# Query and key weights loaded in quarters, their product summed quarter by quarter, and the edge ranges read elsewhere: the opening of a two-layer graph kernel

## The chip, the cores and the metric

The kernel runs on one core of a Trainium2 chip. The metric is the device time of one execution in microseconds (us), less is better. TensorE is called PE here, VectorE DVE, ScalarE ACT, GpSimd POOL; SP is the engine that issues most of the DMA transfers. PSUM is the memory that PE writes its products to.

## The reference, cut to what matters

Two layers over 1024 nodes with 512 features and 16384 edges; the change touches the opening of the first, from the inputs to the table of edges.

```python
def _L0_gnn_ref(x, edge_index, Wq, bq, Wk, bk, Wv, bv):
    q = x @ Wq + bq
    k = x @ Wk + bk
    v = x @ Wv + bv
    adj = jnp.zeros((N, N)).at[edge_index[0], edge_index[1]].set(1.0)
    a = q @ k.T / jnp.sqrt(q.shape[-1])
    a = a * adj + (1.0 - adj) * NEG
    return jax.nn.softmax(a, axis=-1) @ v

xn = _layernorm(x)
x = x + _L0_gnn_ref(xn, edge_index, ...) + _L0_mix_ref(xn[None], ...)[0]
x = x + _L0_ffn_ref(_layernorm(x)[None], ...)[0]
...
```

## The kernel before, in words

All engines run one program each, written out by hand in the order in which it is to happen; semaphores tie them together. PE writes to four PSUM slots in turn, in the order of the list that `job_table` makes (`BEFORE_COUNTS`, then for each tile t the job `counts` and the jobs of `BETWEEN[t]`). `begin(name, i)` on PE waits until the job that had the slot before has been copied out by DVE or ACT, and `need` waits until an operand has been.

**The opening.** SP issues its loads in one queue: the edge list, `wqT` and `wkT` (1 MB each, the transposed query and key weights), the input `x` in four pieces of two row tiles, `winT`, then biases and further weights. DVE turns the edge list into ranges: edges are sorted by destination, so for each of the 8 destination tiles there is a first column of edges, an end and a running offset. They are 8 x 3 integers in SBUF (`bnd_i`), made with two small products on PE (jobs `bounds` and `before`). Every engine that later loops over edges needs them in its registers: `read_bounds(t)` reads the three numbers of tile t, one `value_load` each, and `bounds_made` says that they are there. PE reads all eight tiles inside job `M`, DVE four of them right after it has made them and four after the keys' maximum (line 1397), ACT in three places.

**The work on the input.** DVE takes mean and variance of the 8 row tiles (`x_stats`, lines 1316 and 1317) in two halves, ACT the root (line 861) and the normalised rows `XN` (line 864). The scores q k^T are computed as xn M xn^T with M = Wq Wk^T / sqrt(512): job `M` (two slots, i = 0 and 1, two blocks of 128 rows each) sums over four quarters k of the weights' inner dimension. M is split into a rounded part `MR` (ACT, line 868) and a rest `ML` (DVE, line 1348). Job `wqk` is a small product of `winT`; `xT0` turns `XN` (PE, line 2006), and ACT and DVE split the result into `X0R` (line 877) and `X0L` (line 1360). DVE also makes `wcol`, four sums of products of the query weights with a bias (line 1340), which ACT needs (line 874) before `X0R`. Then come, on PE, `b0`, `kq` and `q0` (24 products each of three for every k, from `parts`), `qtr`, `ekt`, a second `q0`, `kx` and `qsT`.

**The counts.** For each destination tile PE sums products of one-hot rows; DVE makes these rows (`onehots`, lines 1420 and 1422) in a ring of 4 buffers, four outside the loop and the others inside a loop whose bounds come from the registers. After the loop for tile t DVE does the copying out for the jobs of `BETWEEN[t-1]` (`V0L`, line 1365, and `X`, line 1378).

`W_ROUND` tells which load into a weight slot a reader waits for; `load_weight` counts each load into `w_loaded`.

Of the kernel before, what the change touches and what calls it, by code (L numbers as in the profile page):

```python
# [24 lines left out]
D = 512  # L25
E = 16384
P = 128
TT = N // P
# [14 lines left out]
GC = 4  # L43
# [172 lines left out]
for _s in range(WSLOTS):  # L216
    _names = [n for n, s in WEIGHTS if s == _s]
    for _i, _n in enumerate(_names):
        W_ROUND[_n], W_BEFORE[_n] = _i + 1, _names[_i - 1] if _i else None


def build(nc, a, out):
# [5 lines left out]
    with ctx:  # L228
# [3 lines left out]
        def sem(name):  # L232
            return ctx.enter_context(nc.semaphore(name))
# [140 lines left out]
        for l in range(L):  # L374
# [52 lines left out]
            sem(n) for n in ("psum_full", "dve_evacuated", "act_evacuated", "xT_evacuated"))  # L427
        w_loaded = [sem(f"w_loaded{s}") for s in range(WSLOTS)]
        row_loaded = [sem(f"row_loaded{s}") for s in range(2)]
        x_loaded = [sem(f"x_loaded{j}") for j in range(4)]  # L430
# [127 lines left out]
        def _(sp):  # L558
# [15 lines left out]

            for name in ("wqT", "wkT"):
                load_weight(name)
            x_v = a["x"].rearrange("(t p) d -> p t d", p=P)
# [239 lines left out]
        def _(act):  # L817
# [34 lines left out]
            def read_bounds(t):  # L852
# [3 lines left out]
                               act.value_load(bnd_i[t:t + 1, 2:3], min_val=0, max_val=SHIFT + TT * (EC + GC))))  # L856

            for hf in range(2):
                half = slice(hf * 4, hf * 4 + 4)
                act.wait_ge(x_var, hf + 1)  # L860
                nc.scalar.activation(rstd[:, half], rstd[:, half], ACT.Sqrt).then_inc(x_std, 1)
                act.wait_ge(x_shift_made, hf + 1)
                for t in range(hf * 4, hf * 4 + 4):
                    nc.scalar.activation(XN[:, t, :], X[:, t, :], ACT.Identity, bias=xshift[:, t:t + 1],
                                         scale=rstd[:, t:t + 1]).then_inc(rows_normed, 1)
            for j in range(2):
                src = full(act, "M", j)
                nc.scalar.activation(MR[:, 2 * j:2 * j + 2, :], src.rearrange("p (c n) -> p c n", c=2), ACT.Copy,
                                     scale=float(D) ** -0.5).then_inc(m_rounded, 1)
            src = full(act, "wqk", 0)  # L870
# [25 lines left out]
            for t in range(2, 4):  # L896
                read_bounds(t)
            act.wait_ge(queries_shifted, 1)
            nc.scalar.activation(ql, ql, ACT.Exp).then_inc(queries_exp, 1)
            copy_out(ek, "ekt", 0, lambda s: s[:, 0:256].rearrange("p (t n) -> p t n", t=TT))  # L900
            round_query(1)
# [304 lines left out]
        def _(dve):  # L1206
# [103 lines left out]

            for t in range(TT // 2):
                read_bounds(t)


            def x_stats(t):
# [19 lines left out]
            x_scale(1)  # L1335

            dve.wait_ge(wqn_loaded, 16)
            dve.wait_ge(bias_rows_loaded, 16)
# [5 lines left out]
            ins.then_inc(wcol_made, 1)  # L1344
            for j in range(2):
                src = full(dve, "M", j).rearrange("p (c n) -> p c n", c=2)
                dve.wait_ge(m_rounded, j + 1)
                nc.vector.scalar_tensor_tensor(ML[:, 2 * j:2 * j + 2, :], src, float(D) ** -0.5,
                                               MR[:, 2 * j:2 * j + 2, :].bitcast(fp32), ALU.mult, ALU.subtract).then_inc(dve_evacuated, 1)
            src = full(dve, "wqk", 0)  # L1350
# [41 lines left out]
            nc.vector.tensor_reduce(kmax, kqT[0:32, :], AX.X, ALU.max, negate=True).then_inc(keys_max_ready, 1)  # L1392
            for t in range(TT // 2, TT):
                read_bounds(t)
# [30 lines left out]
            for t in range(TT):  # L1425
                first, end, before = ranges[t]
                for b in range(GC):
                    onehots(first, before, t, b, True)
                with dve.Fori(first + GC, end, GC) as g:
                    for b in range(GC):  # L1430
                        onehots(g, before, t, b, b == 0)
                for job in BETWEEN[t - 1] if t else ():
                    between(*job)
# [465 lines left out]
        def _(pe):  # L1899
# [30 lines left out]

            def parts(dst, lhsT_of, rhs_of, n_k):


                for k in range(n_k):
                    (a, al), (b, bl) = lhsT_of(k), rhs_of(k)
                    mm(dst, a, b, k == 0, False)
                    mm(dst, a, bl, False, False)
                    last = mm(dst, al, b, False, k == n_k - 1)
                return last

# [76 lines left out]

            pe.wait_ge(const_made, 1)
            pe.wait_ge(mm_bounds, 1)
            slot = begin("bounds", 0)  # L2020
# [3 lines left out]

            ranges = []

            def read_bounds(t):
                pe.wait_ge(bounds_made, 1)
                ranges.append((pe.value_load(bnd_i[t:t + 1, 0:1], min_val=0, max_val=EC - 1),
                               pe.value_load(bnd_i[t:t + 1, 1:2], min_val=1, max_val=EC + 2 * GC - 1),  # L2030
                               pe.value_load(bnd_i[t:t + 1, 2:3], min_val=0, max_val=SHIFT + TT * (EC + GC))))

            def mixer_step(name, i):
# [20 lines left out]
                elif name == "M":  # L2054
                    w_ready(pe, "wqT")
                    w_ready(pe, "wkT")
                    for hf in range(2):
                        c = 2 * i + hf
                        for k in range(FC):
                            last = mm(slot[:, hf * D:(hf + 1) * D], wtile("wqT")[:, k, c * P:(c + 1) * P], wtile("wkT")[:, k, :],  # L2060
                                      k == 0, k == FC - 1)
                            if k % 2 == 0:
                                read_bounds(4 * i + 2 * hf + k // 2)
                elif name == "xT0":
# [5 lines left out]
                elif name == "kq":  # L2070
                    need("wqk", 0)
                    wait(wcol_made, 2)
                    for hf in range(2):
                        need("xT0", 2 * hf, 2 * hf + 1)
                        hs = slice(hf * D, (hf + 1) * D)
                        last = parts(slot[0:97, hs], lambda k: (wqkR[:, k, 0:97], wqkL[:, k, 0:97]), lambda k: (X0R[:, k, hs], X0L[:, k, hs]), FC)
                elif name == "qtr":
# [49 lines left out]
                elif name == "q0":  # L2127
                    need("M", 0, 1)
                    need("xT0", *range(4))
                    cs = slice(i * P, (i + 1) * P)  # L2130
                    for hf in range(2):
                        hs = slice(hf * D, (hf + 1) * D)
                        last = parts(slot[:, hs], lambda k: (MR[:, k, cs], ML[:, k, cs]), lambda k: (X0R[:, k, hs], X0L[:, k, hs]), FC)
                end(last)

            for job in BEFORE_COUNTS:
                mixer_step(*job)
# [430 lines left out]
```

## Time and profile before

| | us |
|---|---|
| times of the three runs | 995.23, 995.32, 992.61 |
| their median | 995.23 |
| time of the execution that was profiled | 993.52 |
| its span, first to last instruction | 991.6 |
| PE busy | 940.9 (95%) |
| DVE busy | 629.2 (63%) |
| ACT busy | 520.7 (53%) |
| POOL busy | 251.8 (25%) |

The profile is of one execution; its span is 1.9 us shorter than its time, and that difference lies around the program. Of the chain of work that ended last PE holds 82%, DVE 8%, time of issue 3%, ACT 2%. PE's first slice of forty (about 25 us) is busy to 6 tenths, all others but the last three to 9.

### The profile page before, as it was taken

The numbers are of one execution on the slowest core, as the hardware profiler recorded it, in microseconds if no ns is written. First come the engines' busy times: TensorE is split into PE (matmuls) and PEld (weight loads), VectorE is DVE, ScalarE is ACT, GpSimd is POOL, SyncE is SP. The second block draws the span as 40 slices with busy tenths as digits, with TensorE's granted clock in tenths as the row PEclk, the third lists the DMA queues.
The fourth block names the chain that finished last, engine by engine and source line by source line (L and its number), as shares of the span: only waits on it lengthen the run. The fifth ranks groups of instructions, "written<-read, shape, count | busy, mean of one in ns | idle before, by whom it ended". The sixth has DMA issues, their size and how long they took to land.

```text
span 991.6 us, 15481 instructions
## 1 busy us (share of the span) xinstructions
PE 940.9 (95%) x5456; PEld 691.6 (70%) x5456; DVE 629.2 (63%) x1095; ACT 520.7 (53%) x807; POOL 251.8 (25%) x133
## 2 busy tenths in 40 slices
PE   6999999999999999999999999999999999999926
PEld 2745545888887886887777767777777777777624
DVE  4776566557777324438666776366487666755795
ACT  1655453555734213308666676345476666662474
POOL 2000000499943061410000029313100000481200
PEclk9999999999999999999999999999999999999979
DMA  9201100000200121145655576111065665730202
GB/s 325 90 1 43 43 1 22 1 1 1 86 1 11 52 76 43 64 149 178 183 169 173 171 227 178 43 43 44 0 213 178 182 183 176 237 109 11 88 0 85
DMA packets 58866, 96.16 MB, mean 97 GB/s; under 512 B 7277, under 2 KB 38189, under 8 KB 58287
## 3 DMA queue, kind: packets, MB, share of 16 engines
q1 hardware_dynamic: 55454, 93.11, 29.7%
q10 hardware_dynamic: 3344, 2.15, 0.7%
q8 instruction: 43, 0.70, 0.3%
q14 instruction: 25, 0.20, 0.1%
HBM read 59.58 MB, written 33.55 MB: 94 GB/s over the span
## 4 chain that ended last, share of the span: by engine, by line
PE 82%; DVE 8%; issue 3%; ACT 2%; POOL 2%; DMA 1%; DVEq 1%; SPq 0%; ACTq 0%; POOLq 0%
PE slots L1919 72%; PE slots L2006 10%; POOL WL L731 1%; POOL X L753 1%; DVE XT L1615 1%; DMA blocks<-FL 1%; DVE st L1316 1%; DVE X L1804 0%; DVE XT L1652 0%; DVE PT L1870 0%; DVE SM L1781 0%; ACT KRR L1109 0%; DVE st L1620 0%; DVE KRL L1751 0%; DMA PT<-blocks 0%
## 5 line engine op out<-in xcount | busy, mean ns | idle before, releaser
L1919 PE MATMUL slots<-PT,XN 128*64 128x256 f32 x1024 | 117.6, 382 | 0.5 <-DMA PT<-blocks 0.4
L1919 PE MATMUL slots<-KS,QS 64*128 64x512 f32 x768 | 107.4, 406 | 5.5 <-DVE nm L1702 5.1
L1702 DVE CUSTOM_DVE_ANT_0 SM<-slots,MASK 128x1024 f32<-128x1024 f32 x64 | 75.7, 1220 | 50.0 <-PE slots L1919 50.0
L1919 PEld LDWEIGHTS slots<-PT,XN 128*64 128x64 f32 x1024 | 72.8, 137 | 42.2 <-issue 11.8
L778 POOL TENSOR_TENSOR QS<-QF,QS 128x512 fp32r<-128x512 f32 x16 | 20.7, 1295 | 315.3 <-ACT QS L1059 315.3
L1919 PEld LDWEIGHTS slots<-KS,QS 64*128 64x128 f32 x768 | 72.8, 184 | 24.2 <-issue 11.3
L1043 ACT ACTIVATE SM<-SM,nm 128x1024 f32<-128x1024 f32 x64 | 73.3, 1146 | 26.8 <-DVE nm L1702 26.8
L821 ACT ACTIVATE PT<-slots 128x1024 f32<-128x1024 f32 x68 | 69.4, 1020 | 33.2 <-PE slots L2006 27.0
L1043 ACT ACTIVATE PT<-PT,nm 128x1024 f32<-128x1024 f32 x64 | 73.3, 1145 | 12.6 <-DVE nm L1702 11.3
L1702 DVE CUSTOM_DVE_ANT_0 PT<-slots,MASK 128x1024 f32<-128x1024 f32 x64 | 75.2, 1211 | 4.1 <-PE slots L1919 4.0
L1919 PE MATMUL slots<-PT 128*128 128x512 bf16 (+3 forms) x392 | 75.9, 363 | 1.2 <-DVE PT L1534 0.9
L1919 PEld LDWEIGHTS slots<-PT 128*128 128x128 bf16 (+2 forms) x392 | 34.8, 113 | 44.2 <-DVE PT L1422 21.4
L1422 DVE TENSOR_SCALAR PT<-PT 128x1024 bf16<-128x1024 f16 x148 | 64.2, 481 | 0.3 <-PE slots L1919 0.2
L711 POOL TENSOR_SCALAR PT<-PT 128x1024 f32<-128x1024 bf16 x8 | 8.4, 1050 | 179.4 <-ACT PT L941 178.9
L2006 PEld LDWEIGHTS slots<-ident,SM 128*128 128x128 f32 x376 | 41.3, 140 | 13.7 <-issue 10.8
L2006 PE MATMUL slots<-ident,SM 128*128 128x128 f32 x376 | 49.7, 277 | 0.1
L2006 PE MATMUL slots<-ident,PT 128*128 128x128 f32 x356 | 46.1, 274 | 0.2 <-DVE PT L1254 0.2
L2006 PEld LDWEIGHTS slots<-ident,PT 128*128 128x128 f32 x356 | 40.1, 140 | 8.6 <-issue 3.7
L1919 PE MATMUL slots<-SXR,WL 128*128 128x512 f32 x104 | 40.8, 392 | 0.0
L1420 DVE TENSOR_SCALAR PT<-PT 128x128 bf16<-128x128 f16 x61 | 15.3, 251 | 38.2 <-PE slots L1919 37.9
L1919 PE MATMUL slots<-WL,XTR 128*128 128x512 f32 x96 | 37.7, 393 | 0.0
L1713 DVE STREAM_TRANSPOSE FL<-PT 128x1024 f32<-128x1024 f32 x28 | 34.7, 1239 | 0.2
(432 smaller groups left out, 2199.8 us busy)
## 6 DMA issues: line engine op xcount, KB each, us to landing
blocks<-FL SPq DMA_DIRECT2D x56, 512.0 KB, 3.2
PT<-blocks SPq DMA_DIRECT2D x224, 128.0 KB, 3.5
X<-in_x SPq DMA_DIRECT2D x4, 512.0 KB, 11.1
W<-in_wout SPq DMA_DIRECT2D x2, 1024.0 KB, 6.3
W<-in_gq SPq DMA_DIRECT2D x2, 1024.0 KB, 5.1
W<-in_gk SPq DMA_DIRECT2D x2, 1024.0 KB, 5.4
spill<-X SPq DMA_DIRECT2D x4, 512.0 KB, 2.6
SXR<-XTR SPq DMA_DIRECT2D x1, 2048.0 KB, 8.5
```

Source lines behind the costliest of these rows:

```text
L731: nc.gpsimd.tensor_tensor(REST[name][:], split_source(pool, name), ROUNDED[name][:].bitcast(fp32), ALU.subtract).then_inc(w_split, 1)
L753: nc.gpsimd.tensor_tensor(X[:, t, :], X[:, t, :], row("L1_mix_bout"), ALU.add).then_inc(x1_biased, 1)
L778: nc.gpsimd.tensor_tensor(QS[:, j % 2, 1, :], QF[:], QS[:, j % 2, 0, :].bitcast(fp32), ALU.subtract).then_inc(q_split, 1)
L821: nc.scalar.activation(dst, src, ACT.Copy).then_inc(act_evacuated, 1)
L1043: nc.scalar.activation(SMs[n % SMB], SMs[n % SMB], ACT.Exp, bias=nm[:, n % 8:n % 8 + 1], scale=-1.0, accum_out=ls[:, pair % 2, 2 * t + e:2 ...
L1316: link(nc.vector.bn_stats(st[:, t, :], X[:, t, :]))
L1420: nc.vector.tensor_scalar(dstrow[:, b, :], iota[:, t * P:(t + 1) * P], dst_f[:, bass.ds(g + b, 1)], None, ALU.is_equal)
L1422: nc.vector.tensor_scalar(srcrow[:, b, :], iota, src_f[:, bass.ds(g + b, 1)], None, ALU.is_equal).then_inc(onehot_ready, 1)
L1702: nc.vector.tensor_tensor_reduce(out=SMs[n % SMB], in0=src, in1=MASK[:, unit(n)[2], :], scale=-1.0, scalar=-0.1 * NO_EDGE, op0=ALU.add, op ...
L1713: nc.vector.transpose(FL[:, i % FLIP_BUFFERS, :].rearrange("p (j s q) -> p s j q", s=TT, j=4), SMs[n % SMB].rearrange("p (s j q) -> p s j ...
L1919: return nc.tensor.matmul(o_, lhsT, rhs, start=start, stop=stop)
L2006: return nc.tensor.transpose(slot_part, src, ident[0:rows, 0:rows])
```

## The change

- SP loads `wqT` and `wkT` in quarters of 128 rows (256 KB each), in turn, on the same queue: eight DMAs for two. Each pair of quarters has its own semaphore, `wqk_loaded[k]`. (`W_ROUND` counts one load less on the two slots that these weights no longer count in.)
- PE: twelve transposes of the identity into a free slot before the first product; then job `M`, i = 0, quarter 0 right after `bounds`, and after `before` the other quarters of i = 0 and all four of i = 1. The order of the sums is by quarter now, with two blocks of rows in each.
- PE reads the ranges in other places: those of tiles 0 to 3 behind the products of `M`, i = 1, those of tiles 4 and 5 in `kq`, those of 6 and 7 in the first `q0` (one read behind the three products of each k below 3, through `between`).
- DVE no longer reads ranges before `x_stats`. It reads tiles 0 to 3 where it read 4 to 7; tiles 4 and 5 between the first four one-hots of tile 0 and its loop, tile 6 behind the loop of tile 2 and tile 7 behind that of tile 4.
- ACT rounds M's first half behind the fourth row tile of `XN` and the second behind the sixth; DVE makes `ML` before `wcol`.
- ACT copies `ek` out before it waits for the shifted queries, no longer behind them.

```diff
-        W_ROUND[_n], W_BEFORE[_n] = _i + 1, _names[_i - 1] if _i else None
+        W_ROUND[_n], W_BEFORE[_n] = _i + (_s == 2), _names[_i - 1] if _i else None
...
+        wqk_loaded = [sem(f"wqk_loaded{k}") for k in range(FC)]
...
-            for name in ("wqT", "wkT"):
-                load_weight(name)
+            for k in range(FC):
+                for name in ("wqT", "wkT"):
+                    sp.dma_start(wtile(name)[:, k, :], a[name][k * P:(k + 1) * P, :]).then_inc(wqk_loaded[k], 16)
...
+            def round_m(j):
+                src = full(act, "M", j)
+                nc.scalar.activation(MR[:, 2 * j:2 * j + 2, :], src.rearrange("p (c n) -> p c n", c=2), ACT.Copy,
+                                     scale=float(D) ** -0.5).then_inc(m_rounded, 1)
...
                     nc.scalar.activation(XN[:, t, :], X[:, t, :], ACT.Identity, bias=xshift[:, t:t + 1],
                                          scale=rstd[:, t:t + 1]).then_inc(rows_normed, 1)
-            for j in range(2):
-                src = full(act, "M", j)
...
+                    if t in (3, 5):
+                        round_m(hf)
...
+            copy_out(ek, "ekt", 0, lambda s: s[:, 0:256].rearrange("p (t n) -> p t n", t=TT))
             act.wait_ge(queries_shifted, 1)
             nc.scalar.activation(ql, ql, ACT.Exp).then_inc(queries_exp, 1)
-            copy_out(ek, "ekt", 0, lambda s: s[:, 0:256].rearrange("p (t n) -> p t n", t=TT))
...
-            for t in range(TT // 2):
-                read_bounds(t)
...
             x_scale(1)
+            def rest_of_m(j):
...
+            rest_of_m(0)
+            rest_of_m(1)
             dve.wait_ge(wqn_loaded, 16)
...
-            for t in range(TT // 2, TT):
+            for t in range(4):
                 read_bounds(t)
...
                 for b in range(GC):
                     onehots(first, before, t, b, True)
+                if t == 0:
+                    read_bounds(4)
+                    read_bounds(5)
                 with dve.Fori(first + GC, end, GC) as g:
                     for b in range(GC):
                         onehots(g, before, t, b, b == 0)
+                if t in (2, 4):
+                    read_bounds(5 + t // 2)
                 for job in BETWEEN[t - 1] if t else ():
                     between(*job)
...
                     last = mm(dst, al, b, False, k == n_k - 1)
+                    between(k)
...
             pe.wait_ge(const_made, 1)
+            warm = begin("M", 1)
+            for i in range(12):
+                nc.tensor.transpose(warm[:, i % TT * P:(i % TT + 1) * P], ident[:], ident[:])
             pe.wait_ge(mm_bounds, 1)
...
+            def key_query_step(i, k):
+
+                wait(wqk_loaded[k], 32)
+                for hf in range(2):
+                    c = 2 * i + hf
+                    last = mm(slot_of("M", i)[:, hf * D:(hf + 1) * D], wtile("wqT")[:, k, c * P:(c + 1) * P], wtile("wkT")[:, k, :],
+                              k == 0, k == FC - 1)
+                return last
...
                 elif name == "M":
...
-                            if k % 2 == 0:
-                                read_bounds(4 * i + 2 * hf + k // 2)
+                    for k in range(1 - i, FC):
+                        last = key_query_step(i, k)
+                        if i == 1:
+                            for _ in range(3):
+                                read_bound(k)
...
+                                     lambda k: read_bound(4 + hf) if k < 3 else None)
...
+                                     lambda k: read_bound(6 + hf) if i == 0 and k < 3 else None)
...
+            begin("M", 0)
+            key_query_step(0, 0)
             for job in BEFORE_COUNTS:
                 mixer_step(*job)
```

How the rows move, at three places. In these rows a read is a `TENSOR_LOAD` with two `ISA` instructions behind it; `slots` is PSUM, `W` holds the weights, `ls` the ranges.

PE, from the start to the first reads, before:

```order
L1919 MATMUL slots<-ident,rl 8x128 [waits minmax_made,const_made]
L1919 MATMUL slots<-ident,rl 8x128
L1919 MATMUL slots<-QF 8x1 [waits bnd_made,prefix_sums_made]
L1919 MATMUL slots<-QF 8x1
L1919 MATMUL slots<-W 128x512 [waits w_loaded1,w_loaded0]
L2029 TENSOR_LOAD ls [waits bounds_made]
L2029 ISA x2
```

And now:

```order
L2031 MATMUL slots<-ident 128x128 x11
L1928 MATMUL slots<-ident,rl 8x128 [waits minmax_made]
L1928 MATMUL slots<-ident,rl 8x128
L1928 MATMUL slots<-W 128x512 [waits wqk_loaded0]
L1928 MATMUL slots<-W 128x512
L1928 MATMUL slots<-QF 8x1 [waits bnd_made,prefix_sums_made]
L1928 MATMUL slots<-QF 8x1
L1928 MATMUL slots<-W 128x512 [waits wqk_loaded1]
L1928 MATMUL slots<-W 128x512
L1928 MATMUL slots<-W 128x512 [waits wqk_loaded2]
```

Two products of `W` have come ahead of the `QF` product, each further pair waits for its own quarter, and no read stands before the second half of `M`.

DVE, the last of four tiles' reads ahead of the first statistics (`BN_STATS`), before:

```order
L1307 TENSOR_LOAD ls [waits bounds_made]
L1307 ISA x2
L1308 TENSOR_LOAD ls
L1308 ISA x2
L1309 TENSOR_LOAD ls
L1309 ISA x2
L1316 BN_STATS st<-X 128x6 [waits x_loaded0]
```

And now, from the last step of the ranges on:

```order
L1306 CAST ls<-QF 8x3 [waits dve_evacuated]
L1307 TENSOR_SCALAR PT<-PT 128x140
L1317 BN_STATS st<-X 128x6 [waits x_loaded0]
L1318 BN_AGGR mv<-st 128x2 [waits dve_link]
L1317 BN_STATS st<-X 128x6 [waits dve_link]
```

All twelve reads are gone from there.

DVE, the end of the loop of tile 4 and what follows, before:

```order
L1429 COMPARE_AND_BRANCH
L1365 TENSOR_TENSOR V0L<-slots,V0R 128x1024 [waits v0_rounded,psum_full]
L1378 TENSOR_TENSOR X<-slots,X 128x1024 [waits psum_full]
L1418 ISA
L1420 ISA [waits onehot_used]
```

And now:

```order
L1436 COMPARE_AND_BRANCH
L1312 TENSOR_LOAD ls [waits bounds_made]
L1312 ISA x2
L1313 TENSOR_LOAD ls
L1313 ISA x2
L1314 TENSOR_LOAD ls
L1314 ISA x2
L1369 TENSOR_TENSOR V0L<-slots,V0R 128x1024 [waits v0_rounded,psum_full]
L1382 TENSOR_TENSOR X<-slots,X 128x1024 [waits psum_full]
```

Three reads stand between the loop and the two copies.

## Rows read from the trace of the kernel before

**Rows 1.** The chain that ended last, 5 to 36 us: start, duration, engine and line.

```profile
5.79 1.03 PE slots L1919 x4
...
10.40 0.46 DVEq L1307
...
18.10 0.71 DVE st L1316
...
22.08 0.21 ACT rstd L861
...
26.59 0.21 ACT rstd L861
...
27.24 2.93 ACT XN L864 x4
30.17 0.92 ACT MR L868
...
31.18 1.24 DVE ML L1348
...
35.55 12.10 PE slots L1919 x64
```

**Rows 2.** Timeline, SP's issues: start, duration, line, transfer, count.

```profile
2.29 2.54 SPq L579 DMA_DIRECT2D X<-in_x  x4
...
7.11 3.99 SPq L582 DMA_DIRECT2D MASK<-in_wq  x1
```

**Rows 3.** DMA issues at 2.3 and 7.1 us: size, us from issue to landing.

```profile
X<-in_x SPq DMA_DIRECT2D x1, 512.0 KB, 9.8
...
MASK<-in_wq SPq DMA_DIRECT2D x1, 1024.0 KB, 17.0
```

**Rows 4.** Busy time by stretch: PE, PEld, DVE, ACT, POOL, PEclk, DMA share, GB/s.

```profile
0.00:5.00 5.00, 0.00 (x0) 0.00 (x0) 1.46 (x9) 0.00 (x0) 3.96 (x18) 1.00 0.54 178
```

**Rows 5.** PE's groups, 10.6 to 27.75 us: count, busy us, mean ns, idle before.

```profile
L1919 PE MATMUL slots<-W 128*128 128x512 f32 x32 | 17.1, 693 | 0.9 <-DMA W<-in_wkT 0.8 <-issue 0.2
```

**Rows 6.** Timeline, weight loads of PE in job M: start, duration.

```profile
15.59 0.34 PEld L1919 LDWEIGHTS slots<-W 128*128 128x128 f32 x1 [0.52 <-issue]
16.45 0.23 PEld L1919 LDWEIGHTS slots<-W 128*128 128x128 f32 x1 [0.52 <-issue]
16.92 0.19 PEld L1919 LDWEIGHTS slots<-W 128*128 128x128 f32 x1 [0.24 <-issue]
17.35 0.19 PEld L1919 LDWEIGHTS slots<-W 128*128 128x128 f32 x1 [0.24 <-issue]
```

**Rows 7.** Line 2029, first read of each tile on PE: ns min/median/max, first and last start.

```profile
L2029 PEldq TENSOR_LOAD <-ls x8: 303/309/496, 10.7 to 24.8; - x8
```

**Rows 8.** Timeline of DVE, ACT and PE, 27 to 36 us.

```profile
27.17 0.69 DVE L1340 CUSTOM_DVE_ANT_0 PT<-MASK,PT 128x512 f32<-128x512 f32 x1
...
32.37 1.03 ACT L877 ACTIVATE X0R<-slots 128x1024 fp32r<-128x1024 f32 x1
...
33.98 4.61 DVE L1360 TENSOR_TENSOR X0L<-slots,X0R 128x1024 fp32r<-128x1024 f32 x4
...
35.28 0.78 PEld L1919 LDWEIGHTS slots<-cols,MASK 128*96 128x96 f32 x8
```

**Rows 9.** Timeline of DVE in the counts: start, duration, in brackets the wait before.

```profile
63.49 0.26 DVE L1420 TENSOR_SCALAR PT<-PT 128x128 bf16<-128x128 f16 x1 [3.81 <-PE slots L1919]
...
125.13 0.26 DVE L1420 TENSOR_SCALAR PT<-PT 128x128 bf16<-128x128 f16 x1 [7.45 <-PE slots L1919]
...
147.71 0.48 DVE L1422 TENSOR_SCALAR PT<-PT 128x1024 bf16<-128x1024 f16 x1
148.99 0.26 DVE L1420 TENSOR_SCALAR PT<-PT 128x128 bf16<-128x128 f16 x1 [0.80 <-PE slots L1919]
```

**Rows 10.** Timeline of PE near the end: transposes after a long wait.

```profile
965.02 5.33 PE L2006 MATMUL slots<-ident 128*128 128x128 f32 x30 [14.36 <-DVE X L1807]
```

**Rows 11.** Busy time in the microsecond from 968, columns as in rows 4.

```profile
968.00:969.00 1.00, 1.00 (x8) 1.00 (x7) 0.97 (x6) 0.46 (x1) 0.00 (x0) 0.58 0.00 0
```

More of the change, by code:

```diff
@@ L865, in _ @@
                                          scale=rstd[:, t:t + 1]).then_inc(rows_normed, 1)
-            for j in range(2):
-                src = full(act, "M", j)
-                nc.scalar.activation(MR[:, 2 * j:2 * j + 2, :], src.rearrange("p (c n) -> p c n", c=2), ACT.Copy,
-                                     scale=float(D) ** -0.5).then_inc(m_rounded, 1)
+                    if t in (3, 5):
+                        round_m(hf)
             src = full(act, "wqk", 0)
@@ L1335, in _ @@
             x_scale(1)
+            def rest_of_m(j):
+                src = full(dve, "M", j).rearrange("p (c n) -> p c n", c=2)
+                dve.wait_ge(m_rounded, j + 1)
+                nc.vector.scalar_tensor_tensor(ML[:, 2 * j:2 * j + 2, :], src, float(D) ** -0.5,
+                                               MR[:, 2 * j:2 * j + 2, :].bitcast(fp32), ALU.mult, ALU.subtract).then_inc(dve_evacuated, 1)
+            rest_of_m(0)
+            rest_of_m(1)
             dve.wait_ge(wqn_loaded, 16)
@@ L1344, in _ @@
             ins.then_inc(wcol_made, 1)
[L1345 to L1349, printed above, removed]
             src = full(dve, "wqk", 0)
@@ L1929, in halves, with parts @@
                 return last
-            def parts(dst, lhsT_of, rhs_of, n_k):
+            def parts(dst, lhsT_of, rhs_of, n_k, between=lambda k: None):
                 for k in range(n_k):
@@ L2022, in _, with read_bound @@
             end(mm(slot[0:8, P:2 * P], cm8[:, 8:16], ident[:], True, True))
[L2025 to L2031, printed above, removed]
+            ranges = [[] for _ in range(TT)]
+            limits = ((0, EC - 1), (1, EC + 2 * GC - 1), (0, SHIFT + TT * (EC + GC)))
+            def read_bound(t):
+                wait(bounds_made, 1)
+                n = len(ranges[t])
+                low, high = limits[n]
+                ranges[t].append(pe.value_load(bnd_i[t:t + 1, n:n + 1], min_val=low, max_val=high))
+            def key_query_step(i, k):
[5 more added lines that the diff above has]
+                return last
             def mixer_step(name, i):
@@ L2054, in mixer_step @@
                 elif name == "M":
[L2055 to L2061, printed above, removed]
-                            if k % 2 == 0:
-                                read_bounds(4 * i + 2 * hf + k // 2)
+                    for k in range(1 - i, FC):
[3 more added lines that the diff above has]
+                                read_bound(k)
                 elif name == "xT0":
@@ L2075, in mixer_step @@
                         hs = slice(hf * D, (hf + 1) * D)
-                        last = parts(slot[0:97, hs], lambda k: (wqkR[:, k, 0:97], wqkL[:, k, 0:97]), lambda k: (X0R[:, k, hs], X0L[:, k, hs]), FC)
+                        last = parts(slot[0:97, hs], lambda k: (wqkR[:, k, 0:97], wqkL[:, k, 0:97]), lambda k: (X0R[:, k, hs], X0L[:, k, hs]), FC,
+                                     lambda k: read_bound(4 + hf) if k < 3 else None)
                 elif name == "qtr":
@@ L2132, in mixer_step @@
                         hs = slice(hf * D, (hf + 1) * D)
-                        last = parts(slot[:, hs], lambda k: (MR[:, k, cs], ML[:, k, cs]), lambda k: (X0R[:, k, hs], X0L[:, k, hs]), FC)
+                        last = parts(slot[:, hs], lambda k: (MR[:, k, cs], ML[:, k, cs]), lambda k: (X0R[:, k, hs], X0L[:, k, hs]), FC,
+                                     lambda k: read_bound(6 + hf) if i == 0 and k < 3 else None)
                 end(last)
+            begin("M", 0)
+            key_query_step(0, 0)
             for job in BEFORE_COUNTS:
```

## The prediction, made before the change was run

> **What bounds the kernel now.** I read the chain of waits first, then the timeline of its first 36 us, then the DMA issues, then DVE's waits in the counts.
>
> From 35.55 us the chain runs on PE alone, 64 products in 12.10 us and so on into the counts [rows 1]: whatever lets PE reach that point earlier moves all that follows. Before it, the chain is not on PE. DVE has made the edge ranges at 10.40 and takes until 18.10 to read twelve of them, 0.64 us each, with no work on the input done meanwhile. Then come two halves of statistics, each ended by ACT's root (22.08 and 26.59), four row tiles of `XN` (2.93), both halves of `MR` from 30.17 (0.92 each), `ML` (1.24), the turned input, its split, and `b0` at 35.28 [rows 1, 8]. The input's first piece is issued at 2.29 and lands 9.8 later, at 12.1 [rows 2, 3]: DVE leaves it lying for 6 us.
>
> PE's own job `M` is close behind. It is 32 products of 17.1 us in all, the first two of which wait for `wkT` [rows 5]. Their weight loads follow each other at 0.86 (15.59 to 16.45) and then at 0.43 (16.92 to 17.35) [rows 6]: the lower level of TensorE's clock, 1.2 GHz, and then 2.4. The first product begins at about 10.7, so the rise came some 5.8 us into unbroken work. `M` ends near 27.8, and ACT comes for it only at 30.17. So the reads on DVE bound the opening, with `M` 2.4 us behind them; an edit of one alone would soon meet the other.
>
> **The change part by part.**
>
> *DVE's reads before the statistics go.* Statistics begin when the input's first piece has landed, at 12.15 and not 18.10: 5.95 earlier. The later pieces follow fast enough (four are issued within 2.54 us [rows 2], and DVE needs one per 2.0, half of 22.08 - 18.10). First root 22.08 - 5.95 = 16.13; `XN` 0 to 3, by the spacing of the second half (26.59 to 27.24, then 2.93), 16.78 to 19.71; first `MR` to 20.63. The second root is due at 26.59 - 5.95 = 20.64, so this `MR` costs nothing. `XN` 4 and 5 run from 21.29 to 22.75, then the second `MR` to 23.7 if `M` is done by then, `ML` to 24.95. Only now comes `wcol`, four products of 0.69, about 2.8 in all [rows 8]: 27.75. Its weights were issued at 7.11 and land 17.0 later, at 24.1 [rows 2, 3], 0.8 before they are wanted. ACT's column takes about 0.2, like the root, and `X0R` 1.03 [rows 8]: 29.0. The first `X0L` is a quarter of 4.61: 30.15, and `b0` starts 0.15 later, as it does now (33.98 + 1.15 = 35.13, then 35.28). **30.3 against 35.28: 4.9 us gained.** PE has turned the input by then, since the seventh and eighth rows of `XN` end near 25.2, and `wqk` before that.
>
> *`M` in quarters* has to be done by 22.75. `bounds` ends at 6.8 [rows 1]. By 5.0 us the core has moved 178 GB/s x 5 us = 0.89 MB [rows 4]; the edge list and the first two quarters are 0.72 MB, so they should be there. Quarter 0 is four records, 3.4 us at the lower clock: 10.2, when the ranges' last product has long had its operand. 28 records are left, 12.0 us at 0.43: 22.2 with the clock up by then, and half a microsecond later for every microsecond that it is not. I take a rise at 10.6 (between 3.8 us, [rows 10, 11], and 5.8 us after `bounds` begins at 5.79), `M` done at 22.4, no cost. The DMAs are eight for two: SP issues at up to 0.64 us each [rows 2], 5.1 us in all, and the input would go out at 6.4. It still queues behind 2.1 MB of weights; I take no delay, with up to 1.5 us as the other bound, for pieces that move less well. The reads behind i = 1 cost nothing: 24 of them ran in the shadow of `M` before, one tile's three every 2.0 us (10.7 to 24.8 in seven steps [rows 7]), while products came without a gap; now there are 12, with PE's queue ahead of them.
>
> *PE's reads in `kq` and `q0`*: 12, each behind three products. A read takes 0.67 (2.0 / 3), three products 0.69 (48 of the 64 in the chain's 12.10 us, after 16 small ones of some 1.1 [rows 1, 8]). That is covered but barely, and the first has no lead. I take 0.2 us in all; the bounds are 0 and 12 x 0.65 = 7.8.
>
> *DVE's reads in the counts.* Tiles 4 and 5: six reads, 3.84 us, where DVE now waits 3.81 for PE [rows 9], and it issues them about one one-hot ahead: 0. Tile 6: three reads, 1.92, where a wait of 7.45 follows: 0; only `V0L` comes later, and PE has a product of `mixM` to do before it wants that slot. Tile 7: 1.92, of which one one-hot (0.48) covers the start, against a wait of 0.80: 1.92 - 0.48 - 0.80 = 0.65 us that PE waits for one-hots of tile 5. Should these waits have shrunk, the cost is up to 7.7; I take 0.65.
>
> *At nothing*: DVE's reads behind the keys' maximum (twelve before, twelve now); the earlier copy of `ek`, which PE wants only after `q0`; the twelve transposes, which end before `bounds` has its operand; the semaphores.
>
> Sum: 4.9 - 0.2 - 0.65 = 4.05, say 4.0 us. The profiled execution, 993.52, would become 989.5. It lies 1.7 below the median of 995.23, and the four executions together average 994.2; from that I forecast **990.2 us**. About 0.3% (3.0 us) is what a measurement of this kernel can tell from no change, and the forecast is not far beyond it.
>
> **A rule against a row.** The transposes at the start do no work; they can only bring the clock up. The trace has such a case: at 965.02, after 14.36 us without work, PE begins 30 transposes [rows 10], and the granted clock of 968 to 969 is 0.58 [rows 11], a mean of half and full: it rose with nothing but transposes done for about 3.8 us. The Trainium skill, in "TensorE: Matmul & The Clock Gate", Part 4 on PE-mode transpose, says that the full clock does not engage for transposes, which do not count as busy in the same way. The trace disagrees here. By the rule the twelve would be worth nothing, and the sum would fall towards that of the third rival below.
>
> **The rivals.**
>
> 1. *The input lands late.* Eight DMAs in front of it move less well than two, and 1.5 us of the 4.9 are lost, one for one, since the statistics now start on the landing. For it: nothing waits between landing and DVE any more. Against it: bytes and order are the same. 4.05 - 1.5 = 2.5: 991.7.
>
> 2. *PE's reads hold the products* in `kq` and `q0`: each stops the next three until it is through. 7.8 for 0.2: 4.05 - 7.6 = -3.6, **997.8, slower**. It decides against the change from 4.3 us on, more than half of every read. For it: 0.67 against 0.69 leaves no room. Against it: in `M` reads of the same length cost nothing.
>
> 3. *The clock rises late.* Counted from the first quarter alone (6.8) and as slow as before (5.8 us), the rise is at 12.6, `M` ends at 10.2 + 2.4 / 2 + 12.0 = 23.4, ACT's second `MR` starts 0.8 later, and so does all behind it: 3.2 gained, 991.0.
>
> 4. *The change does not do what it says in the counts*: by then DVE lags PE, the waits of 3.81 and 0.80 are gone, and most of 5.8 us of reads for tiles 4, 5 and 7 stands on the path: 4.9 - 0.2 - 5 is no change, 994.5. Against it: both engines are moved alike.
>
> **How the numbers follow.** Forecast 0.62, first rival 0.15, second 0.05, third 0.10, fourth 0.08. The forecast's own range is 988.5 to 992.0, for 0.4 us either way in the terms and what separates executions (992.61 to 995.32). The range for 8 in 10 reaches over the first and third rival: 988.2 to 993.4, leaving out the second, the fourth, and the edges. Faster by over 0.3%: 0.55 of the forecast's 0.62, 0.06 of the third, 0.03 of the first: 0.64. Slower: the second, 0.05, and 0.02 of the fourth: 0.07. Within: 0.29.
>
> **What would show it.** Right: statistics start at about 12.2, `XN` rows 0 to 3 end near 19.7, the second `MR` starts at about 22.8, `b0` at 30.3; the weight loads of `M` reach a spacing of 0.43 before 12 us; no gaps between the products of `kq`; DVE's wait before tile 0's loop near zero and PE's gap at the first one-hots of tile 5 about 0.65 longer. Wrong: the first statistics after 13 us (first rival), products of `kq` in groups of three with gaps (second), `M` ending after 23 (third), or PE waiting for DVE at the start of tile 0's loop (fourth). A gain at `b0` that is not there at the last count would make the forecast wrong in its cheap terms; a gain that is there and not at the end, in its premise that PE alone bounds the rest.

## The result, and the profile after

The changed kernel takes **992.07 us** (median of 14 executions, 990.31 to 993.36), the kernel before 993.71 (14, 992.30 to 995.32). The ratio is 0.9981, with a 95% interval of 0.9973 to 0.9990: 1.9 us less, somewhere from 1.0 to 2.7. That is faster by less than 0.3%, where 4.0 us had been forecast. The profiled execution took 990.31, with a span of 988.4, which is 3.2 us shorter than the span before. One execution of the repeat below took 1908.94 us, about twice the others, and is left out of every number here.

First the chain of waits of the changed kernel in its opening (start, duration, engine and line).

```profile
5.59 0.67 SPq L578
6.30 6.57 DMA X<-in_x
12.90 0.70 DVE st L1317
...
23.56 0.91 ACT MR L862
24.56 0.06 DVE ML L1341
24.62 1.08 issue
25.70 0.68 DVE PT L1349
...
28.63 0.21 ACT wqkR L879
28.84 0.92 ACT X0R L882
...
29.85 1.23 DVE X0L L1364
```

DVE's twelve reads have left the chain [rows 1], and the statistics start 5.2 us earlier, at 12.90. In front of them stands a transfer now: the input's first piece is issued at 6.30, behind the last of the eight quarters, and lands at 12.87, where it landed at 12.1 before [rows 2, 3]. At the chain's other end stands `wcol` (line 1349), behind `ML`: it runs from 25.70 to 28.6, and ACT's column and `X0R` wait for it.

PE's timeline over the same stretch, first three rows of the kernel before (`wqk`, `b0` and the first product of `kq`), then the changed kernel:

```profile
27.75 3.71 PE L1919 MATMUL slots<-MASK,W 128*128 128x96 f32 x32
...
35.39 0.76 PE L1919 MATMUL slots<-cols,MASK 128*96 128x1 f32 x8
...
36.39 0.48 PE L1919 MATMUL slots<-X0R,wqkR 128*97 128x512 f32 x1
```

```profile
17.59 5.31 PE L1928 MATMUL slots<-W 128*128 128x512 f32 x12
22.74 3.71 PE L1928 MATMUL slots<-MASK,W 128*128 128x96 f32 x32
26.28 3.93 PE L2016 MATMUL slots<-ident,XN 128*128 128x128 f32 x32
31.13 0.84 PE L1928 MATMUL slots<-cols,MASK 128*96 128x1 f32 x8 [0.91 <-DVE X0L L1364]
...
32.26 0.47 PE L1928 MATMUL slots<-X0R,wqkR 128*97 128x512 f32 x1
```

`M` ends at 22.74 and not 27.75, and `b0` starts at 31.13, 4.26 earlier than its first product did before (35.39). From `M` to `b0` PE has more time than work: 0.91 of waiting shows in the last bracket.

Of the 4.1 us that PE leads by at the first product of `kq`, 3.9 are there at the first counts, 2.6 after tile 1's. The stretches of the profile show where most of that difference went (columns as in [rows 4], PEclk the third from the end):

```profile
4.00:5.00 1.00, 1.00 (x6) 0.67 (x5) 0.69 (x4) 0.00 (x0) 0.92 (x3) 1.00 0.39 84
88.00:90.00 2.00, 1.78 (x11) 1.28 (x12) 0.00 (x0) 0.00 (x0) 0.00 (x0) 0.71 0.00 0
90.00:92.00 2.00, 2.00 (x6) 0.76 (x5) 1.39 (x4) 0.31 (x1) 0.00 (x0) 0.50 0.81 261
92.00:94.00 2.00, 2.00 (x11) 0.78 (x9) 1.63 (x5) 1.36 (x5) 0.00 (x0) 0.94 0.69 263
```

From 90 to 92 the granted clock is 0.50, the lower level, and only six products run where eleven run in the next stretch, at 0.94. It fell at 88.8, at the end of 32 records of 32 columns each (job `xmT`, 85.35 to 89.0). The profile of before has the same records and no such place. The first line explains the late input in part: from 4 to 5 us the queues moved only 84 GB/s, with the DMA engines busy to 0.39.

Three more rows, of DVE at tile 0 and of PE at tile 5, there first the kernel before, then the changed one:

```profile
59.01 0.25 DVE L1424 TENSOR_SCALAR PT<-PT 128x128 bf16<-128x128 f16 x1 [3.46 <-PE slots L1928]
...
148.23 5.38 PE L1919 MATMUL slots<-PT 128*128 128x512 bf16 x26
...
145.63 5.69 PE L1928 MATMUL slots<-PT 128*128 128x512 bf16 x26
```

The wait at tile 0 reads 3.46 and not near zero as the prediction expected. A register read is not counted as busy, and the reads of tiles 4 and 5 start between 54.47 and 57.58, while the last one-hots finish and inside this wait; nothing waited for them. Tile 7's read shows on PE: its 26 products took 5.38 before and take 5.69 now. That is the price of the read, 0.30, not 0.65.

### The profile page after: what moved, and what is told of

It is laid out like the page before. It is cut to its first block, busy times and chain, and to the rows that moved or that the text cites. A ratio compares the mean times of both kernels' runs of the same rounds, so it can differ in the third digit from the quotient of the medians.

```text
span 988.4 us, 15500 instructions
## 1 busy us (share of the span) xinstructions
PE 943.3 (95%) x5460; PEld 693.8 (70%) x5468; DVE 629.2 (64%) x1095; ACT 520.6 (53%) x807; POOL 251.8 (25%) x133
## 4 chain that ended last, share of the span: by engine, by line
PE 83%; DVE 8%; issue 3%; ACT 2%; POOL 2%; DMA 1%; SPq 1%; ACTq 0%; DVEq 0%; POOLq 0%
PE slots L1928 73%; PE slots L2016 10%; POOL WL L733 1%; POOL X L755 1%; DVE XT L1624 1%; DMA X<-in_x 1%; DVE st L1317 1%; DVE X L1813 0%; DVE XT L1661 0%; SPq L578 0%; DVE PT L1879 0%; DVE SM L1790 0%; ACT KRR L1114 0%; DVE st L1629 0%; DVE KRL L1760 0%
## 5 line engine op out<-in xcount | busy, mean ns | idle before, releaser
L1928 PEld LDWEIGHTS slots<-PT,XN 128*64 128x64 f32 x1024 | 72.0, 137 | 42.3 <-issue 11.2
L1048 ACT ACTIVATE PT<-PT,nm 128x1024 f32<-128x1024 f32 x64 | 73.3, 1145 | 12.5 <-DVE nm L1711 11.2
```

The lines of the kernel that those rows point to most:

```text
L1048: nc.scalar.activation(SMs[n % SMB], SMs[n % SMB], ACT.Exp, bias=nm[:, n % 8:n % 8 + 1], scale=-1.0, accum_out=ls[:, pair % 2, 2 * t + e:2 ...
L1928: return nc.tensor.matmul(o_, lhsT, rhs, start=start, stop=stop)
```

## The experiments

All are edits of the changed kernel, except the last. "Lead" is how much earlier PE reaches the same product than in the first profile of the kernel before.

**The changed kernel again.** No edit.

> The changed kernel once more, nothing edited. Theory A (the opening's gain is whole, and what is missing at the end is chance): the first product of kq is again 4.1 us earlier than before, and the stretch at half clock that cost 1.3 us at tile 1's first counts in the first profile is not there this time, or stands somewhere else. Theory B (the counts take part of the gain back every time): PE's lead over the kernel before falls from 3.9 to about 2.6 us at tile 1 again, and to 2.1 at tile 6. Time by either: 991 to 992.5 us, 0.997 to 0.999 of before.

992.18 us, ratio 0.9969 (0.9955 to 0.9983); by the medians of this run (994.11 for the kernel before) it is 0.9981. Its PE timeline and stretches:

```profile
21.40 3.71 PE L1928 MATMUL slots<-MASK,W 128*128 128x96 f32 x32
24.95 2.78 PE L2016 MATMUL slots<-ident,XN 128*128 128x128 f32 x24
29.46 1.09 PE L2016 MATMUL slots<-ident,XN 128*128 128x128 f32 x8 [1.73 <-DVE wqkL L1356]
31.47 0.84 PE L1928 MATMUL slots<-cols,MASK 128*96 128x1 f32 x8 [0.92 <-DVE X0L L1364]
```

```profile
30.00:32.00 2.00, 1.08 (x12) 0.85 (x10) 1.81 (x2) 2.00 (x4) 0.00 (x0) 1.00 0.47 176
32.00:34.00 2.00, 1.98 (x16) 1.38 (x16) 2.00 (x3) 2.00 (x3) 0.00 (x0) 0.77 0.04 15
34.00:36.00 2.00, 2.00 (x6) 1.39 (x5) 1.97 (x4) 0.69 (x1) 0.00 (x0) 0.50 0.00 0
36.00:38.00 2.00, 2.00 (x9) 1.33 (x9) 1.93 (x7) 0.00 (x0) 0.00 (x0) 0.87 0.00 0
```

Here the clock rose at 5.78 (10.32 in the first profile), `M` ended 1.3 us earlier, and it gained nothing: `b0` hangs on DVE and starts at 31.47. PE waited 1.73 and 0.92, and then the clock fell inside `kq`. The lead went from 3.79 at `kq` to 2.02 at the first counts. At tile 1 it fell again, by 1.47. Both theories missed a part: the lead at `kq` was 3.8 and not 4.1, the fall at tile 1 did come again, and there was a second one that neither had.

**DVE's reads back ahead of the statistics.**

```diff
+            for t in range(4):
+                read_bounds(t)
             def x_stats(t):
...
-            for t in range(4):
+            for t in range(4, TT):
                 read_bounds(t)
...
-                if t == 0:
-                    read_bounds(4)
-                    read_bounds(5)
...
-                if t in (2, 4):
-                    read_bounds(5 + t // 2)
```

> Part undone: DVE reads twelve numbers ahead of the statistics again, the other twelve behind the keys' maximum, none in the counts. Quarters, M's order, wcol behind ML stay as changed. Theory: the statistics start at 18.1 to 18.3 as before, the second MR follows the sixth row of XN at 28.8, ML ends at 31.0, wcol (2.8) at 33.8, b0 starts at 36.4, 1.0 us later than in the kernel before. So no gain is left: 994.7 us, 1.0 above before; DVE's reads in the counts are gone, which gives at most 0.6 back. Rival: the quarters carry a gain of their own, b0 below 35.4 and the time below before.

998.09 us, 1.0036 (1.0025 to 1.0047): slower than the kernel before, and by more than expected. PE, with `M` done at 21.36 and nothing to do, gets 0.50 of the clock for most of `kq`:

```profile
26.00:30.00 4.00, 1.10 (x8) 0.86 (x8) 2.33 (x4) 3.56 (x6) 0.00 (x0) 0.86 1.05 386
30.00:34.00 4.00, 2.26 (x10) 1.86 (x11) 3.62 (x11) 1.62 (x4) 0.00 (x0) 0.50 0.25 93
34.00:38.00 4.00, 3.96 (x26) 3.37 (x25) 3.56 (x4) 3.61 (x6) 0.00 (x0) 0.50 0.00 0
38.00:42.00 4.00, 4.00 (x11) 2.68 (x10) 3.90 (x10) 1.43 (x1) 0.00 (x0) 0.50 0.00 0
```

The first product of `kq` is 1.0 late as expected; by the first counts it is 3.5. The quarters alone gain nothing, and the clock, which fell at 28.9 while PE waited for rows to turn, makes them a loss.

**Whole loads again.**

```diff
-            for k in range(FC):
-                for name in ("wqT", "wkT"):
-                    sp.dma_start(wtile(name)[:, k, :], ...).then_inc(wqk_loaded[k], 16)
+            for name in ("wqT", "wkT"):
+                sp.dma_start(wtile(name), ...).then_inc(wqk_loaded[0], 16)
...
-                wait(wqk_loaded[k], 32)
+                wait(wqk_loaded[0], 32)
...
-                    for k in range(1 - i, FC):
+                    for k in range(FC):
...
-            begin("M", 0)
-            key_query_step(0, 0)
```

> Part undone: the two weights come in one load each, M waits for both and starts behind the ranges' product; everything else stays as changed. Theory (two bounds, one behind the other): the statistics start at 12.2, XN rows 0 to 5 are made by 22.8, and ACT then waits for M's second half, which ends at 26.0 to 27.8; ML, wcol and the split follow, b0 at 33.5 to 35.2: 992.5 to 993.8 us, at most 1.3 below before, though the statistics start 6 us earlier. Rival: the move of DVE's reads carries the gain alone, b0 below 32.5 and the time below 991.5. The first piece of the input should land at 12.1, 0.75 earlier than with the eight quarters.

993.42 us, 0.9989 (0.9978 to 1.0000). The statistics start at 11.98, `M` ends at 26.23, and DVE waits for it through ACT:

```profile
27.56 1.22 DVE L1340 SCALAR_TENSOR_TENSOR ML<-slots,MR 128x1024 fp32r<-128x1024 f32 x1 [5.33 <-ACT MR L861]
```

`b0` starts at 34.12, 1.27 earlier than before. The two bounds stood one behind the other: each edit alone gives at most 1.3 us, both together 4.1 at `kq`.

**The small loads later.** ACT issues six small loads (4 to 16 KB) from 1.5 us on. First behind the input's first piece, then behind the first quarter:

```diff
             act.wait_ge(bd_cleared, 1)
+            act.wait_ge(x_loaded[0], 16)
```

> Six small loads that ACT issues at 1.5 to 5.9 us now wait for the input's first piece. In the changed kernel the queue moved only 84 GB/s from 4 to 5 us, and the input's first piece landed at 12.87 and not at 12.1. If the many small packets of ACT's six loads do that, the piece lands at 12.1 or earlier, statistics start 0.7 us earlier and so does b0 (30.4 for 31.13): 991.3 us, 0.7 below the changed kernel. If it is the eight issues on SP, the piece lands at 12.9 as now and the time does not change. Nobody wants the small loads before the product wqk at 22.7; they should land by 20.

993.19 us, 0.9993 (0.9979 to 1.0007), with the input early and the gain eaten elsewhere:

```profile
17.10 0.21 ACT L869 ACTIVATE rstd<-rstd 128x4 f32<-128x4 f32 x1
...
24.29 6.86 PE L1929 MATMUL slots<-MASK,W 128*128 128x96 f32 x32 [2.78 <-DMA MASK<-in_mv]
```

The statistics started at 11.68 (12.90), but ACT's table load, behind the issues, pushed the root to 17.10, and PE waited 2.78 for the last small load; the clock fell and `wqk` took 6.86 for 3.71. So:

```diff
+            act.wait_ge(wqk_loaded[0], 32)
```

> ACT issues its six small loads behind the first quarter of the weights, at about 6.7 us, not at 1.5 and not behind the input as in the earlier run, where the last landed at 24.3 and PE waited 2.78 us for it. The input's first piece should again land near 11.7 for 12.87, the small loads by 20, ahead of the product that wants them. Theory: the statistics start 1 us earlier than in the changed kernel, XN rows 4 and 5 are done by 22.0, and ACT waits for M (21.4 to 22.7) instead: 0.3 to 0.9 us gained, b0 at 30.3 to 30.8, 991.4 us. Rival: the small packets now hold up the later pieces of the input or the third and fourth quarter as much, and nothing is gained.

990.21 us, 0.9967 (0.9955 to 0.9980). The statistics start at 11.70 and `b0` at 29.93, 1.2 earlier than in the first profile of the change; the clock then fell in `kq` all the same and took 1.4 of it back. The ratio's interval overlaps that of the changed kernel. With the small loads out of the way SP issues each quarter in 0.43 us and the input's first piece at 5.06 for 6.30. The eight issues alone did not make the input late here (11.70), nor did the small loads beside whole weights (11.98 in the run above); with both the statistics start at 12.90 to 13.40 in six profiles.

**wcol ahead of the rest of M.**

```diff
             rest_of_m(0)
-            rest_of_m(1)
             dve.wait_ge(wqn_loaded, 16)
...
             ins.then_inc(wcol_made, 1)
+            rest_of_m(1)
```

> DVE makes wcol ahead of ML's second half, not behind it. In the changed kernel DVE has nothing to do from 23.5 to 24.56, wcol runs from 25.70 to 28.5, and X0R waits for it; PE meanwhile waits 1.73 us ahead of the last turned rows and 0.92 ahead of b0 (second profile). Theory (DVE's chain MR, ML, wcol bounds the opening after the change, and PE's gaps behind M let the granted clock fall in some executions): wcol 24.0 to 26.8, ML 28.0, b0 at 29.6 to 30.2 for 31.13 to 31.47, and PE's gaps are 1 us shorter, so that the clock holds in kq: 990.8 us, about 1.2 below the changed kernel, 0.9967 of before. Rival (PE's own work, 3.71 of wqk and 3.7 of turning behind M, bounds by then): b0 at 30.6 or later, and no more than 0.5 us gained.

**988.89 us, 0.9956** (0.9941 to 0.9972), 4.4 us below before. From 6.91 to 60 us the chain of waits has no engine but PE in it:

```profile
1.74 5.12 DMA W<-in_wkT
...
6.91 19.71 PE slots L1928 x68
26.62 3.49 PE slots L2016 x32
30.12 0.93 PE slots L1928 x16
...
31.07 11.26 PE slots L1928 x48
```

The first theory holds: DVE's `wcol` behind `ML` was what the opening waited for after the change. `b0` starts at 29.95, PE has no gap, and no clock fell in this profile before 949 us. Its lead is 5.32 at `kq` and 5.33 at the first counts, so PE's reads in `kq` and `q0`, which are still there, cost nothing.

**PE turns two pairs of row tiles twice.** No other edit; it fills PE's wait.

> PE turns the second and third pair of row tiles of XN twice, into the same place: 32 more records of 0.12 us, 1.9 us, where it waited before. Theory (idle PE behind M lets the clock fall, and that takes back part of the gain): no stretch at half clock between M and the end of q0, in the profile and in most executions; the last turned rows end at 30.6 to 30.8 for 30.55, b0 at most 0.2 later, and the median comes down by 0.5 to 1.0 us, to 991.3. Rival (the clock in kq does not matter for the median, which differs by what happens later): 992.1 to 992.4 us, no gain or 0.2 lost.

991.37 us, 0.9980 (0.9969 to 0.9991), against 0.9981 and 0.9969 for the changed kernel. The profile has no fall in `kq`, as the theory said. But its clock rose only at 10.13, and the first profile of the changed kernel, with a rise at 10.32 and nothing filled, has no fall there either; and the input landed at 13.4. Neither this profile nor the ratio tells the two theories apart.

**Without the twelve transposes**, in the changed kernel and in the one with `wcol` ahead:

```diff
-            warm = begin("M", 1)
-            for i in range(12):
-                nc.tensor.transpose(warm[...], ident[:], ident[:])
```

> Part undone: no twelve transposes at the start. The granted clock rose at 10.32 and at 5.78 in two profiles of the changed kernel, at 16.53 in the one of before. If the transposes bring the rise about, it now comes at 11 to 14 us, M ends at 23.3 to 24.5 (22.74 and 21.40 with them), ACT's second MR and all behind it start 0.5 to 1.3 us later: 992.6 to 993.4 us. If they do nothing (the rule for transposes), M ends where it did, by 22.8, and the time stays at 992.1.

> wcol ahead of ML's second half, without the twelve transposes. PE has no gap between M and kq in that kernel, so a later rise of the clock would be passed on whole. If the transposes bring the rise forward (early rises at 5.0 to 6.9 us stand in four of seven profiles that have them, and 11.17 in the one without), M ends at 22.8 to 23.5 in most executions, and the time is 0.3 to 1.0 us longer than with them: 989.2 to 989.9. If they are worth nothing, 988.9 as with them.

991.52 us, 0.9979 (0.9966 to 0.9992), and 989.16, 0.9950 (0.9937 to 0.9963). The clock rose at 11.17 and 11.71, `M` ended at 22.77 and 23.29. Neither time differs from that with the transposes by more than the intervals.

**Both edits, and tile 7's read moved.**

```diff
-                if t in (2, 4):
-                    read_bounds(5 + t // 2)
+                if t == 2:
+                    read_bounds(6)
+                    read_bounds(7)
```

> Both edits that gained: wcol ahead of ML's second half, and the six small loads behind the first quarter. With wcol ahead PE has no gap from M to kq any more (M ends at 22.92, b0 at 29.95), so PE's own work bounds there. Theory: the earlier input helps only where the clock rises early (M's end at 21.4): b0 between 29.2 and 29.95, 988.2 to 988.9 us, at most 0.7 below the kernel with wcol ahead alone. Rival: with M early PE waits for DVE again, the granted clock falls in kq, and 989.5 to 990.5 us come out.

> As the kernel with both edits, and DVE reads tile 7's numbers behind the loop of tile 2, with tile 6's, where it waited 7.45 us for PE. In seven profiles with tile 7's reads behind tile 4's loop, PE's lead over the kernel before falls by 0.30 at the next tile. Theory: that step of 0.30 is gone and none comes elsewhere: 0.3 us below the kernel with both edits. Rival: six reads in a row, 3.84 us, hold up the copies behind tile 2's loop, PE waits there, and the time is the same or up to 1 us longer.

With both edits 989.00 us, 0.9956 (0.9940 to 0.9971); with the read moved too 989.00, **0.9941** (0.9928 to 0.9954), 5.9 us below before by the ratio and 4.9 by the medians. It is the lowest ratio, but its interval overlaps those of the other three kernels with `wcol` ahead, and the later small loads add nothing to 0.9956 that these times show. In the first of the two the input landed at 13.0 although the small loads were late, in the second at 11.5: that piece's landing is not settled by the small loads alone. PE waited 1.78 in the first, and behind that wait stands a load that none of these edits moves: `wcol` waits for its own weights (line 1 below). DVE does so in all four profiles with `wcol` ahead, for 0.52 to 1.35 us, so this load is what comes next in DVE's chain. The step of 0.30 is gone in the second (line 2):

```profile
24.51 0.69 DVE L1349 CUSTOM_DVE_ANT_0 PT<-MASK,PT 128x512 f32<-128x512 f32 x1 [1.19 <-DMA MASK<-in_wq]
...
143.46 5.38 PE L1930 MATMUL slots<-PT 128*128 128x512 bf16 x26
```

26 products take 5.38 again. The lead drops 0.24 at tile 3 instead, no more than rows of neighbouring products shift from one profile to the next, so what the move is worth in time is not shown.

**The kernel before again.** No edit of it.

> The kernel before, nothing edited, for a second profile of it. Theory: it too loses 1.3 to 1.7 us for each stretch at half clock between the first rise and 950 us, and its executions differ by how many there are: in the profile none gives 992.3 to 993.5 us, one 993.8 to 995. DVE's reads end at 18.1 and b0 starts at 35.4 again, within 0.3 us. Rival: the spread of its times (992.3 to 995.7) has nothing to do with the clock, and a profile at 994 or more shows no such stretch.

994.41 us in this run's executions, ratio 0.9999 (0.9989 to 1.0009). This profile of it has the fall at tile 1:

```profile
92.00:94.00 2.00, 2.00 (x12) 1.18 (x12) 0.60 (x2) 0.00 (x0) 0.00 (x0) 0.74 0.18 14
94.00:96.00 2.00, 2.00 (x6) 0.66 (x5) 1.06 (x4) 0.40 (x2) 0.00 (x0) 0.50 0.83 278
96.00:98.00 2.00, 2.00 (x10) 0.90 (x9) 1.71 (x5) 1.53 (x6) 0.00 (x0) 0.91 0.62 232
```

It cost 1.68 us. The fall in the counts is not of the change's making: of 14 profiles six have it at tile 1 and three at tile 5, each for 1.3 to 1.7 us, and five in neither. DVE's reads ended at 17.4 here and `b0` started at 34.72, 0.7 earlier than in the first profile; the expected 0.3 was too narrow.

## Why the prediction was right or wrong

The direction, the path through the opening and the wide range (988.2 to 993.4) held; the forecast's own range (988.5 to 992.0) was missed by 0.07, and the gain was about half of the forecast. That the wide range holds the result is partly luck: it was widened for a late input and a late clock in `M`; the first came by half, the second did not come, and most of what is missing went to the clock later on, for which the sum has no term. Step by step:

- *DVE's reads go: 4.9 us by `b0`* (35.28 less 30.3 is 4.98). Mis-sized by 0.7: 4.26. The statistics came at 12.90 and not 12.15, half of what the first rival allowed (up to 1.5 us); in other profiles of this order they come after 13, the sign that was set for it. Its cause, eight DMAs for two, is not enough by itself: three of the four profiles that move ACT's small loads away from the quarters have the input early (11.51 to 11.70) with all eight. In the fourth (13.06) it is late all the same, and why stays open.
- *`M` in quarters at no cost.* Right in the profile (clock up at 10.32 for 10.6, `M` done at 22.74 for 22.4), and needed: without the quarters 1.3 us are left of the gain at `b0`.
- *PE's reads: 0.2.* Nothing, by the kernel with `wcol` ahead (lead 5.32 and 5.33). No groups of three with gaps; the second rival is out.
- *DVE's reads in the counts: 0.65.* 0.30, all of it tile 7's. Tiles 4 to 6 cost nothing, as forecast; the fourth rival is out.
- *From `b0` on PE alone bounds, and the lead is carried to the end.* This premise failed. By the terms above some 3.8 us should have arrived; 1.9 did (3.1 in the repeat by its ratio, 1.9 by its medians). The lead is passed on by the work, but the clock differs. The change leaves PE waiting for `wcol` between `M` and `kq`. In the four profiles of this order in which the clock rose early (5.0 to 6.9 us) and nothing filled the wait, it fell before or inside `kq`, for 1.4 to 3.2 us; in the four in which it rose after 10 us it did not. With `wcol` ahead it rose early twice (6.7 and 7.8 us) and did not fall there. What PE did differs too: it waited for 1.15 to 4.69 us in all between `M` and `kq` in the four that fell, and for 0.15 to 1.01 in the four that did not, so an early rise and a longer wait are not told apart. One profile speaks against the wait alone: with both edits PE waited 1.78 behind an early rise, and the clock held.

How often that happens in executions without a profile can be judged only by their mean granted clock. Profiles with no fall between the first rise and the last 40 us have 0.992, with one 0.990 or 0.991, with more of them 0.989 and less. Of the changed kernel's 25 executions seven have 0.990 and the others 0.989 or less; the seven average 990.9 us and the others 992.3. Of the 77 executions of the kernel before that ran beside the experiments 57 have 0.990 or more. So about one fall more for each execution, at 1.3 to 1.8 us, is the size of what is missing.

Two more comparisons point the same way. At the same mean clock the gain is there: in the repeat's run both kernels have executions at 0.984, 0.987, 0.989 and 0.990, and the changed one averages 3.3 to 3.7 us less at each of these values, against 2.3 over all. And the share of executions with 0.990 or more goes with PE's waiting: 17 of 55 where PE waits for `wcol` (the changed kernel, without the transposes, small loads second, whole loads), 2 of 24 in the two kernels with longer waits, 7 of 11 with the wait filled, 18 of 24 with `wcol` ahead. This is still an inference from means, over few executions: no run took the fall in `kq` alone away and moved the median beyond its interval, not even the one that filled the wait. So it is shown that the lead at `kq` does not arrive whole and that the granted clock is lower; that PE's wait for `wcol` is the cause is likely and not shown.

**The rule and the row.** The transposes do bring the clock up: where PE went on to `M` without a long wait, it rose at 5.0 to 7.8 us in six of nine profiles with them and at 10.1 to 10.7 in the other three, and at 11.2 and 11.7 without (with whole loads, where PE waited 4 us in front of `M`, at 14.6). With DVE's reads first it rose at 5.00, when PE had done nothing but the twelve, from 2.20 to 4.95, and one further product. They gained no time that the runs show, since an `M` that is 1.3 us earlier meets DVE's chain and leaves PE idle. The Trainium skill, in "TensorE: Matmul & The Clock Gate", Part 4 on PE-mode transpose, says that the full clock does not engage for transposes. These profiles disagree on the clock, for the fp32 transposes of this kernel.

## What to carry to other kernels

When an edit takes the longest chain away, look at once which engine's order decides next: here four sums of 0.7 us, harmless before, stood in front of the path, and moving one call gave another 1.3 to 2.5 us by the two ratios of the changed kernel. (The four kernels with `wcol` ahead have ratios of 0.9941 to 0.9956, every run with it behind 0.9967 or more.) Time that a full engine gains and then spends waiting may cost it its clock in the work behind the wait, so look at PEclk there before counting a lead as gained. Where a piece is waited for, look at what small loads are queued beside it; here moving them brought the piece forward in three profiles of four.

## What was not expected of the hardware

- The granted clock fell behind stretches in which PE was hardly idle: after 32 records of 32 columns (tile 1) it was 0.50 for the products that followed in six of 14 profiles, one of them of the kernel before.
- With six loads of 4 to 16 KB on ACT's queue beside the quarters the queues moved 84 GB/s from 4 to 5 us, and SP's longest issue of a quarter took 1.19 us; with these loads issued from 6 us on it was 279 GB/s and 0.43 us.
- Twelve register reads on PE, each behind three products of 0.23 us, cost no time that the profile shows, and nine on DVE lay in its waits for PE; the three that met a short wait cost 0.30.
